# First channels of a Toeplitz convolution begun inside the preceding matmul stage, and one shared product formed once

## Chip, core and metric

The kernel runs on one core of one Trainium2 chip. The metric is the device time of one execution in microseconds. The kernel before takes 1685.09 us, the median of 3 runs (1681.9 to 1685.09).

## What is computed

Four residual layers follow one another on x, of 32 batches, 64 channels and 1024 points, in float32:

```
x = x + einsum('bct,bcd->bdt', x, W0[cond])            # L0
gate, up = lora(x, W_gate, A_gate, B_gate), lora(x, W_up, A_up, B_up)
x = x + lora(silu(gate) * up, W_down, A_down, B_down)  # L1, 1024 -> 2752 -> 1024
K = 2 * einsum('hn,hnl->hl', Ct, exp(P)).real          # L2, K is 64 x 1024
y = irfft(rfft(x, 2L) * rfft(K, 2L))[..., :L] + x * D
x = x + y * (arange(L) < length)
x = x + einsum('bct,bcd->bdt', x, W3[subj]) + bias     # L3
```

Here lora(x, W, A, B) is x W plus half of B (A x), with A and B chosen for each batch. L2 is a causal convolution over time with its own kernel for each of the 64 channels.

## The kernel before, in words

**Passes.** The 32 batches are treated in two passes (p = 0 and 1) of two chunks each (c = 0 and 1) of 512 tokens. A pass is L0, the gate and up products for 21 blocks of 128 features (`frame`), the remaining 64 features (`rest_main`, `rest_lora`, `rest_silu`, `rest_out`) with the LoRA products (`unit`), and the down product (`down`). The large products use a scheme of seven products Q1 to Q7 in place of eight block products. Each operand is split into a high part (fp32r, made by ACT) and a low part (the difference, made by DVE), and `split3` (line 1183) forms high·high, high·low and low·high, three matmuls for each 128 rows of contraction.

**The remaining features.** Gate and up of 64 features fill one 128-row tile. `rest_main(p, c)` forms W · x for chunk c in one PSUM bank. For c = 0 it takes operand plane Q1 for the lower half of the contraction (kh = 0) and Q2 for the upper. For c = 1 the lower half is the sum of planes Q1 and Q5, the upper is Q3; so the product of W's lower half with plane Q1 is formed for both chunks. At the start of the second pass the order on PE is `rest_main(1, 0)`, units 0, 1, 2, `rest_lora(1, 0)`, unit 3, `rest_main(1, 1)`, `rest_lora(1, 1)`, and then the frames.

**The down stage.** It is a list of 78 steps (`DOWN`, `ND` = 78), s = 0 to 77, in eight segments. An ordinary step loads 256 KB of weights and 256 KB of activations into a ring of 4 (`draw`), in the steps of `DIFFS` also 256 KB into `ysub` (a ring of 2) which DVE subtracts (`difference`, line 1949). Then ACT splits off the high part (`down_hi`, line 868), DVE the low part (`down_lo`, line 1937), and PE forms 12 matmuls of 512 columns. Steps 66 to 75 are the last segment's products, step 76 is a tail (20 matmuls), step 77 the LoRA part, whose operand POOL gathers (`load_adapt(1, 3)`). SP issues the loads of step s when `down_lo` of step s - 4 is done. The segments' results are added into x1 by DVE (`evac`, line 1959): in the second pass the lower half of the rows of the second chunk at steps 67 and 68 (evacuation 8), the upper half of the rows of the first chunk after step 77 (evacuation 9). x1 of the first pass lies in DRAM and is loaded back in two transfers of 2 MB, one after the loads of step 60, one (line 551) when all loads of the down stage have been issued.

**The convolution's kernel.** During the second pass's down stage the 64 x 1024 kernel K is computed; the result `ksb` is stored to DRAM by POOL (line 837).

**The convolution.** For each channel h SP loads a Toeplitz matrix `rtoep` of 128 x 1024 (512 KB, ring of 4, `load_toep`), ACT turns it round into `toep` and splits the blocks d = 0 and 1 into `toep_h` (line 1147), with DVE for `toep_l` (line 2117). POOL gathers the channel's input `ug` out of x1 (line 856), ACT and DVE split it into `u_hl` (lines 1151 and 2120). PE forms y block by block: block d multiplies input blocks 0 to 7 - d, in (8 - d)·32 columns; d = 0 and 1 take three fp32r matmuls each (line 1453), d = 2 to 7 one fp32 matmul each, which the profile counts as two (line 1456). DVE multiplies y with the mask of lengths (`yv`, line 2127) and adds it to x1 (line 2131). Before channel h PE waits for `toep_ready`, `toep_lo`, `u_lo` and for `y_done` of channel h - 2. All of this starts when evacuation 9 is done:

```
pe.wait_ge(d_ev, EV_DOWN * NP)
with pe.Fori(0, C // TRING) as g:
    for j in range(TRING):
```

**L3.** The 16 pairs of batches' weights are gathered by POOL (`wbd3`, 16 indirect DMAs, line 667) in the last steps of the down stage, and the identity is added by POOL in one instruction (line 847). At the end of the convolution ACT copies `w3hi` in one instruction (line 1155) and POOL subtracts to form `w3lo` in one instruction of 128 x 2048 (line 860).

## Time and profile before

| | |
|---|---|
| median of 3 runs | 1685.09 us (1681.9 to 1685.09) |
| the profiled execution's own time | 1679.54 us |
| its span | 1678.1 us |
| PE busy | 1639.8 us, 98% of the span |
| longest single wait of PE, before the first product of the kernel | 8.2 us |
| granted TensorE clock, mean | 0.997 of full speed |
| first pass starts, second pass starts (PE) | 8.2, 765.7 us |
| convolution starts, L3 starts (PE) | 1492.0, 1636.7 us |

The span is the time from the first to the last event of one profiled execution; its own time is 1.4 us longer. "PE busy" counts matmuls, which are pipelined, so that 98% does not say that PE is at its peak; the waits in the timeline say where it stood still. DVE is busy 75% and ACT 42% of the span.

### The profile page before, as it was taken

The numbers are of one execution on the slowest core, as the hardware profiler recorded it, in microseconds if no ns is written. First come the engines' busy times: TensorE is split into PE (matmuls) and PEld (weight loads), VectorE is DVE, ScalarE is ACT, GpSimd is POOL, SyncE is SP. The second block draws the span as 40 slices with busy tenths as digits, with TensorE's granted clock in tenths as the row PEclk, the third lists the DMA queues.
The fourth block names the chain that finished last, engine by engine and source line by source line (L and its number), as shares of the span: only waits on it lengthen the run. The fifth ranks groups of instructions, "written<-read, shape, count | busy, mean of one in ns | idle before, by whom it ended". The sixth has DMA issues, their size and how long they took to land.

```text
span 1678.1 us, 27107 instructions
## 1 busy us (share of the span) xinstructions
PE 1639.8 (98%) x8664; PEld 1407.5 (84%) x8664; DVE 1266.8 (75%) x1801; ACT 709.6 (42%) x1075; POOL 461.6 (28%) x525
## 2 busy tenths in 40 slices
PE   6899999999999999999999999999999999989998
PEld 6788888888888888888888888888887788889997
DVE  5887878777875877666777776777758988668887
ACT  5343333333333644332433333333334633346656
POOL 6234554444443010012222211122211100442230
PEclk9999999999999999999999999999999999999999
DMA  9546655445455889684333333333327787877755
GB/s 283 183 140 187 194 182 155 157 149 170 153 169 219 300 290 306 209 283 152 118 119 103 119 116 107 119 119 100 119 92 235 237 283 256 261 244 241 242 164 201
DMA packets 148090, 313.75 MB, mean 187 GB/s; under 512 B 18242, under 2 KB 42978, under 8 KB 146754
## 3 DMA queue, kind: packets, MB, share of 16 engines
q1 hardware_dynamic: 110578, 218.17, 40.2%
q0 software_dynamic: 20176, 63.43, 11.8%
q10 hardware_dynamic: 17280, 31.46, 5.0%
q8 instruction: 28, 0.46, 0.1%
q14 instruction: 28, 0.23, 0.0%
HBM read 249.78 MB, written 69.50 MB: 190 GB/s over the span
## 4 chain that ended last, share of the span: by engine, by line
PE 77%; DVE 11%; DMA 5%; issue 3%; ACT 2%; POOL 1%; SPq 1%; ACTq 0%; DVEq 0%
PE ps L1183 59%; PE ps L1456 5%; PE ps L1221 4%; PE ps L1453 3%; DVE dhl L1937 2%; DMA ysub<-act_dram 2%; DMA raw<-in_wgu 2%; POOL wbd L667 1%; PE ps L1485 1%; PE ps L1262 1%; PE ps L1260 1%; DVE draw L1949 1%; DVE xop L1838 1%; PE ps L1469 1%; PE ps L1196 1%
## 5 line engine op out<-in xcount | busy, mean ns | idle before, releaser
L1183 PE MATMUL ps<-xop,aop_a 128*128 128x512 f32 x2016 | 472.7, 390 | 0.8 <-DVE aop_a L1861 0.8
L1183 PEld LDWEIGHTS ps<-xop,aop_a 128*128 128x128 f32 x2016 | 372.9, 188 | 75.1 <-issue 1.0
L1183 PE MATMUL ps<-dhl 128*128 128x512 f32 x1680 | 386.0, 390 | 3.3 <-DVE dhl L1937 3.3
L1183 PEld LDWEIGHTS ps<-dhl 128*128 128x128 f32 x1680 | 313.7, 188 | 72.5 <-DVE dhl L1937 7.9
L1183 PE MATMUL ps<-xop,aop_b 128*128 128x512 f32 x1512 | 367.6, 392 | 5.0 <-DVE t L1891 2.9
L1183 PEld LDWEIGHTS ps<-xop,aop_b 128*128 128x128 f32 x1512 | 279.5, 189 | 60.6 <-ACT u L868 2.2
L868 ACT ACTIVATE dhl<-draw 128x1024 fp32r<-128x1024 f32 x156 | 164.9, 1060 | 240.1 <-PE ps L1183 146.0
L1937 DVE TENSOR_TENSOR dhl<-draw,dhl 128x1024 fp32r<-128x1024 f32 x156 | 189.9, 1222 | 66.0 <-ACT dhl L868 65.7
L667 POOL DMA_INDIRECT lb_raw<-in_bgu,row_b x168 | 172.6, 1027 | 72.3 <-issue 38.7
L681 POOL TENSOR_SCALAR row_b<-row_b 128x4 int32<-128x4 int32 x40 | 22.6, 565 | 528.8 <-DVE lb_hl L1878 528.8
L868 ACT ACTIVATE aop_a<-asum 128x512 fp32r<-128x512 f32 x84 | 48.6, 625 | 174.2 <-DVE asum L1853 170.4
L1861 DVE TENSOR_TENSOR aop_b<-raw,aop_b 128x512 fp32r<-128x512 f32 x84 | 59.7, 711 | 77.5 <-ACT aop_b L868 77.5
L1221 PEld LDWEIGHTS ps<-t_hl,lb_hl 128*128 128x128 f32 x672 | 97.2, 190 | 9.8
L1456 PE MATMUL ps<-ug,toep 128*128 128x192 f32 (+5 forms) x768 | 102.3, 284 | 0.0
L1456 PEld LDWEIGHTS ps<-ug,toep 128*128 128x128 f32 x768 | 101.8, 193 | 0.0
L1221 PE MATMUL ps<-t_hl,lb_hl 128*128 128x256 f32 x672 | 100.2, 282 | 0.0
L1861 DVE TENSOR_TENSOR aop_a<-asum,aop_a 128x512 fp32r<-128x512 f32 x84 | 71.6, 890 | 2.8 <-ACT aop_a L868 2.8
L1906 DVE TENSOR_TENSOR g<-ps,u 128x512 f32<-128x512 f32 x42 | 29.0, 690 | 55.1 <-PE ps L1221 55.1
L856 POOL COPY ug<-x1s 128x256 f32 x64 | 42.0, 659 | 100.2 <-PE ps L1456 93.7
L868 ACT ACTIVATE aop_a<-raw 128x512 fp32r<-128x512 f32 x84 | 52.6, 626 | 38.7 <-PE ps L1183 31.3
L981 ACT ACTIVATE g<-ps 128x512 f32<-128x512 f32 x42 | 25.1, 598 | 102.6 <-PE ps L1221 102.6
L868 ACT ACTIVATE aop_b<-raw 128x512 fp32r<-128x512 f32 x84 | 52.8, 628 | 33.7 <-PE ps L1183 31.4
(240 smaller groups left out, 2304.0 us busy)
## 6 DMA issues: line engine op xcount, KB each, us to landing
raw<-in_wgu SPq DMA_DIRECT2D x168, 256.0 KB, 3.7
draw<-act_dram SPq DMA_DIRECT2D x140, 256.0 KB, 4.5
rtoep<-k_dram SPq DMA_DIRECT2D x64, 512.0 KB, 4.5
draw<-ws_dram SPq DMA_DIRECT2D x80, 256.0 KB, 3.5
draw<-in_wd SPq DMA_DIRECT2D x76, 256.0 KB, 3.7
ysub<-act_dram SPq DMA_DIRECT2D x60, 256.0 KB, 4.4
wsum<-in_wds SPq DMA_DIRECT2D x20, 512.0 KB, 3.5
act_dram<-t ACTq DMA_DIRECT2D x40, 256.0 KB, 2.1
```

Source lines behind the costliest of these rows:

```text
L667: pool.indirect_dma_start(out=dst, out_offset=None, in_=table, in_offset=bass.IndirectOffsetOnAxis(ap=index, axis=0)).then_inc(landed, 16)
L681: pool.tensor_scalar(mine, mine, 1.0, None, ALU.add).then_inc(row_next, 1)
L856: pool.tensor_copy(ug[:, j, :, :].rearrange("p l (c b) -> p l c b", c=NCH), x1h[:, :, :, :, g * URING + j]).then_inc(ug_ready, 1)
L868: return act.activation(dst, src, ACT.Copy)
L981: act.activation(g0[:, :], ps[:, BA, :], ACT.Silu).then_inc(silu_done, 1)
L1183: ins = pe.matmul(bank, wt, r, start=start and k == 0 and n == 0, stop=stop and k == nk - 1 and n == 2, skip_group_check=True)
L1221: ins = pe.matmul(bank[:, half * HT:half * HT + HT], tile[:, hl, 4 * c + 2 * half + g, :], t_hl[:, c, g, half, :], start=False, stop=stop ...
L1453: pe.matmul(y[:, d * B:], tile[:, j, block], u_hl[:, j, part, 0:n], start=d == 0 and m == 0, stop=False)
L1456: ins = pe.matmul(y[:, d * B:], toep[:, j, block], u[:, 0:n], start=False, stop=d == KB - 1)
L1861: tt(aop(i, 1), a_source(i), f32(aop(i, 0)), ALU.subtract).then_inc(a_lo, 1)
L1906: tt(g1[:, :], ps[:, BC, :], u2[:, :], ALU.add).then_inc(ev, 1)
L1937: tt(hl[:, 1, :, :], draw[s % RAW_RING][:, :, :], f32(hl[:, 0, :, :]), ALU.subtract).then_inc(d_lo, 1)
```

## The change

**The remaining features, second pass.** `rest_main(1, 0)` is split in two. Its lower half is formed first, ACT copies the bank (the Q1 product) to `t5`, unit 0 follows on PE, and then the upper half. `rest_main(1, 1)` leaves out the Q1 product of its lower half. `rest_out(1, 1)` adds `t5` to gate and up with two additions of DVE, and `rest_silu(1, 1)` waits for the first of them.

**The convolution's first four channels.** Tiles are placed elsewhere in SBUF so that `rtoep`, `toep`, `toep_h` and `toep_l` are free to be written before the down stage ends. The load of x1's first chunk is issued after the loads of step 64. The first four `rtoep` loads are issued after the loads of steps 73, 74, 75 and 76. ACT makes `toep_h` and `toep` of channel 0 after its step 75, of channel 1 after 76, of channels 2 and 3 after 77; DVE makes `toep_l` of channel 0 after its step 76 and of the others after 77. POOL gathers the lower half of `ug` (`ug_low`) when evacuation 8 is done and the upper half after evacuation 9. PE forms blocks 4 to 7 of the four channels, which need the lower half only, right after the down stage, in four banks (0, 1, 4, 5), and then blocks 0 to 3 of each. The high and low part of channel 0's input are read out of x1 directly.

**L3.** `load_adapt(1, 3)` stands after the 12th of the 16 weight gathers. `w3hi` is made before the convolution's loop, and `w3lo` in 16 pieces of 128 x 128, one in every four channels.

The diff, cut:

```
+        (e_last, dd, kzero), at = place(at, [("e_last", [LS, 1], F32), ("dd", [LS, C], F32),
+                                             ("kzero", [C, P], F32)])
...
-        (ksb,), _ = place(first_x1, [("ksb", [LS, C, LS], F32)])
+        (ksb,), _ = place(high, [("ksb", [LS, C, LS], F32)])
...
+        FIRST_Y, FAR = (0, 1, 4, 5), KB // 2
...
@@ SP, down_loads
-                if p:
-                    sp.wait_ge(k_stored, 32)
-                    sp.dma_start(x1s[:, 0, :, :], x1_dram[0]).then_inc(x1_in, 16)
+                    if p and s == 64:
+                        sp.wait_ge(kg, KG_UV)
+                        sp.dma_start(x1s[:, 0, :, :], x1_dram[0]).then_inc(x1_in, 16)
+                    if p and s >= ND - 1 - TRING and s < ND - 1:
+                        sp.wait_ge(k_stored, 32)
+                        load_toep(s - (ND - 1 - TRING), s - (ND - 1 - TRING))
...
@@ POOL
+            pool.wait_ge(k_stored, 16)
...
             for n in range(PAIRS):
+                if n == 12:
+                    load_adapt(1, 3)
                 rows_of(wbd3[:, n, :], w3[:, :], row_w[:, PAIRS + n:PAIRS + n + 1], w3_in)
-            load_adapt(1, 3)
             pool.wait_ge(w3_in, 16 * PAIRS)
             w = wbd3[:, :, 0:P]
             pool.tensor_tensor(w, w, ident[:, :].unsqueeze(1).to_broadcast([P, PAIRS, P]),
                                ALU.add).then_inc(w3_ready, 1)
...
+            def gather_u(j, h, ls, landed):
+                pool.tensor_copy(ug[:, j, ls, :].rearrange("p l (c b) -> p l c b", c=NCH),
+                                 x1h[:, ls, :, :, h]).then_inc(landed, 1)
+            pool.wait_ge(d_ev, n_evd(1, 8, 1))
+            for j in range(URING):
+                gather_u(j, j, slice(0, FAR), ug_low)
             pool.wait_ge(d_ev, EV_DOWN * NP)
+            for j in range(URING):
+                gather_u(j, j, slice(FAR, KB), ug_ready)
+            pool.wait_ge(w3_hi, 1)
+            pool.tensor_tensor(w3lo[:, 0, :], wbd3[:, 0, 0:P], w3hi[:, 0, :].bitcast(F32),
+                               ALU.subtract).then_inc(w3_lo, 1)
+            with pool.Fori(1, C // URING) as g:
                 for j in range(URING):
                     pool.wait_ge(conv_done, g * URING + (j + 1 - URING + CREDIT_CONV))
+                    gather_u(j, g * URING + j, slice(0, KB), ug_ready)
+                pool.tensor_tensor(w3lo[:, g, :], wbd3[:, g, 0:P], w3hi[:, g, :].bitcast(F32),
+                                   ALU.subtract).then_inc(w3_lo, 1)
-            pool.tensor_tensor(w3lo[:, :, :], wbd3[:, :, 0:P], w3hi[:, :, :].bitcast(F32),
-                               ALU.subtract).then_inc(w3_lo, 1)
...
@@ ACT, rest_silu, the second pass's head and down
+                if p and c:
+                    act.wait_ge(rest_sum, 1)
+                    src = t5[0:REST, :]
...
+                    act.wait_ge(rest_first, 1)
+                    copy(t5[:, :], ps[:, REST_BANK[1][0], :]).then_inc(rest_saved, 1)
...
-                             26: [sine_v], 27: [exp_u], 29: [exp_v]})
+                             26: [sine_v], 27: [exp_u], 29: [exp_v], 75: [lambda: toeplitz(0, 0)],
+                             76: [lambda: toeplitz(1, 1)],
+                             77: [lambda: toeplitz(2, 2), lambda: toeplitz(3, 3)]})
...
@@ PE
-            def rest_main(p, c):
+            def rest_main(p, c, khs=(0, 1)):
...
+                    parts = (Q5,) if (p, c, kh) == (1, 1, 0) else x_parts(c, kh)
...
+                if p:
+                    rest_main(p, 0, (0,)).then_inc(rest_first, 1)
+                    unit(p, 0)
+                    pe.wait_ge(rest_saved, 1)
+                    rest_main(p, 0, (1,))
+                else:
+                    rest_main(p, 0)
+                    unit(p, 0)
...
+            pe.wait_ge(d_ev, n_evd(1, 8, 1))
+            for j in range(TRING):
+                pe.wait_ge(toep_ready, j + (1 + TRING))
+                pe.wait_ge(ug_low, j + 1)
+                blocks(j, FIRST_Y[j], range(FAR, KB), True, False)
+            for j in range(TRING):
+                pe.wait_ge(toep_lo, j + (1 + TRING))
+                pe.wait_ge(u_lo, j + 1)
+                near(j, FIRST_Y[j], False)
+                pe.wait_ge(ug_ready, j + 1)
+                blocks(j, FIRST_Y[j], range(SPLIT, FAR), False, True).then_inc(conv_done, 1)
+            with pe.Fori(1, C // TRING) as g:
...
@@ DVE
+                if p and c:
+                    dve.wait_ge(rest_done, 2 * p + c + 1)
+                    tt(t5[0:REST, :], ps[0:REST, REST_BANK[p][c], :], t5[0:REST, :], ALU.add).then_inc(rest_sum, 1)
+                    tt(u3[0:REST, :], up, t5[REST:P, :], ALU.add).then_inc(rest_sum, 1)
...
+                        63: [kernel_rows], 74: [mask_of_lengths], 76: [lambda: toep_low(0, 0)],
+                        77: [lambda: toep_low(1, 1), lambda: toep_low(2, 2), lambda: toep_low(3, 3)]})
...
+            for h in range(TRING):
+                if h + 2 < TRING:
+                    u_low(h + 2, h + 2)
+                else:
+                    conv_lo(h + 2, (h + 2) % TRING)
+                conv_out(h, h, FIRST_Y[h])
```

The order on PE at the start of the second pass, from the LoRA step of the first pass's down stage to the first frame, before (`whl` holds the split weights of the remaining features, in 512 columns, and of the units, in 256):

```order
L1373 MATMUL ps<-t_hl,dhl_102 128x256 x16
L1183 MATMUL ps<-xop,whl 128x512 x24
L1183 MATMUL ps<-xop,whl 128x256 x84
L1221 MATMUL ps<-t_hl,lr_hl 128x256 x8
L1183 MATMUL ps<-xop,whl 128x256 x36
L1183 MATMUL ps<-xop,whl 128x512 x36
L1221 MATMUL ps<-t_hl,lr_hl 128x256 x8
L1183 MATMUL ps<-xop,aop_a 128x512 x36
```

and in the changed program:

```order
L1422 MATMUL ps<-t_hl,dhl_102 128x256 x16
L1229 MATMUL ps<-xop,whl 128x512 x12
L1229 MATMUL ps<-xop,whl 128x256 x24
L1229 MATMUL ps<-xop,whl 128x512 x12
L1229 MATMUL ps<-xop,whl 128x256 x60
L1267 MATMUL ps<-t_hl,lr_hl 128x256 x8
L1229 MATMUL ps<-xop,whl 128x256 x36
L1229 MATMUL ps<-xop,whl 128x512 x24
```

Unit 0's 24 matmuls now stand between the two halves of the first chunk's product, and the second chunk's product has 24 matmuls in place of 36.

SP's queue in the last steps of the second pass's down stage, from the loads of step 73 on, before:

```order
L532 DMA draw_97<-in_wd 128x512
L536 DMA draw_97<-act_dram 128x512
L501 DMA ysub_104<-act_dram 128x512
L532 DMA draw_98<-in_wd 128x512
L536 DMA draw_98<-act_dram 128x512
L501 DMA ysub_103<-act_dram 128x512
L532 DMA draw_99<-in_wd 128x512
L536 DMA draw_99<-act_dram 128x512
L501 DMA ysub_104<-act_dram 128x512
L524 DMA draw_96<-in_wd 128x512 x2
L551 DMA x1s<-x_dram 128x4096
L632 DMA rtoep<-k_dram 128x1024 x4
```

and in the changed program, from the end of step 73's loads on:

```order
L515 DMA ysub_104<-act_dram 128x512
L453 DMA rtoep<-k_dram 128x1024
L546 DMA draw_98<-in_wd 128x512
L550 DMA draw_98<-act_dram 128x512
L515 DMA ysub_103<-act_dram 128x512
L453 DMA rtoep<-k_dram 128x1024
L546 DMA draw_99<-in_wd 128x512
L550 DMA draw_99<-act_dram 128x512
L515 DMA ysub_104<-act_dram 128x512
L453 DMA rtoep<-k_dram 128x1024
L538 DMA draw_96<-in_wd 128x512 x2
L453 DMA rtoep<-k_dram 128x1024
```

Two of the four Toeplitz loads now stand ahead of the last `ysub` load, and x1's load is gone from here.

POOL's queue at the end of the down stage, before:

```order
L667 DMA wbd_150<-in_w,row_w 128x129 x16
L667 DMA draw_97<-in_bd,row_d 128x512 x2
L847 TENSOR_TENSOR wbd_150<-wbd_150,ident 128x16x128
L853 UNCONDITIONAL_BRANCH
```

and in the changed program:

```order
L676 DMA wbd_150<-in_w,row_w 128x129 x12
L676 DMA draw_97<-in_bd,row_d 128x512 x2
L676 DMA wbd_150<-in_w,row_w 128x129 x4
L858 TENSOR_TENSOR wbd_150<-wbd_150,ident 128x16x128
L865 COPY ug<-x1s 128x128 x8
L876 TENSOR_TENSOR w3lo<-wbd_150,w3hi 128x128
```

Four weight gathers now come after the LoRA step's gather, and the half gathers of `ug` stand behind the addition of the identity, which waits for all sixteen.

## Rows read from the trace of the kernel before

**Rows 1.** Page, section 1: busy time and share of the span of each engine
```profile
PE 1639.8 (98%) x8664; PEld 1407.5 (84%) x8664; DVE 1266.8 (75%) x1801; ACT 709.6 (42%) x1075; POOL 461.6 (28%) x525
```

**Rows 2.** Waits of PE, whole run: us in total, times, longest
```profile
PE ps L1453 <- DVE u_hl L2120: 4.2, 1, 4.2
...
PE ps L1453 <- DVE yv L2127: 2.0, 1, 2.0
PE ps L1221 <- DVE lr_hl L1749: 1.9, 1, 1.9
```

**Rows 3.** Timeline of PE, start of the second pass: start us, us, instruction
```profile
765.69 8.50 PE L1183 MATMUL ps<-xop,whl 128*128 128x512 f32 x48
774.42 3.14 PE L1183 MATMUL ps<-xop,whl 128*128 128x256 f32 x24 [0.23 <-DVE whl L1745]
...
784.36 1.21 PE L1221 MATMUL ps<-t_hl,lr_hl 128*128 128x256 f32 x8 [1.94 <-DVE lr_hl L1749]
...
798.87 8.35 PE L1183 MATMUL ps<-xop,aop_a 128*128 128x512 f32 x36
807.05 0.64 PE L1257 MATMUL ps<-act_rest,ad_hl 128*128 128x256 f32 x4
```

**Rows 4.** Timeline of DVE in the same stretch
```profile
767.60 0.42 DVE L1745 TENSOR_TENSOR whl<-wraw,whl 128x256 fp32r<-128x256 f32 x1
...
795.33 0.69 DVE L1861 TENSOR_TENSOR aop_a<-asum,aop_a 128x512 fp32r<-128x512 f32 x1
...
801.28 0.69 DVE L1800 TENSOR_TENSOR act_rest<-u,act_rest 64x512 fp32r<-64x512 f32 x1
```

**Rows 5.** Timeline of PE, end of the down stage and start of the convolution
```profile
1485.61 2.17 PE L1373 MATMUL ps<-t_hl,dhl 128*128 128x256 f32 x16 [0.74 <-DVE dhl L1937]
1491.97 0.50 PE L1453 MATMUL ps<-u_hl,toep_h 128*128 128x256 f32 x2 [4.20 <-DVE u_hl L2120]
...
1500.16 0.48 PE L1453 MATMUL ps<-u_hl,toep_h 128*128 128x256 f32 x2
...
1500.92 1.58 PE L1456 MATMUL ps<-ug,toep 128*128 128x192 f32 x12
1502.34 0.48 PE L1453 MATMUL ps<-u_hl,toep_h 128*128 128x256 f32 x2
```

**Rows 6.** Windows: us, PE PEld DVE ACT POOL busy, PEclk, DMA share, GB/s
```profile
1465.00:1470.00 5.00, 5.00 (x24) 4.14 (x23) 3.53 (x4) 1.69 (x3) 3.90 (x4) 1.00 1.03 362
1494.00:1496.00 2.00, 2.00 (x11) 2.00 (x10) 0.38 (x2) 1.36 (x4) 0.18 (x1) 0.50 1.04 213
1500.00:1560.00 60.00, 60.00 (x498) 60.00 (x497) 49.80 (x111) 40.20 (x83) 18.41 (x28) 1.00 0.71 238
```

**Rows 7.** Timeline of all engines around the end of the down stage
```profile
1470.72 0.69 DVE L1949 TENSOR_TENSOR draw<-draw,ysub 128x512 f32<-128x512 f32 x1 [0.59 <-DMA ysub<-act_dram]
1471.33 1.22 DVE L1937 TENSOR_TENSOR dhl<-draw,dhl 128x1024 fp32r<-128x1024 f32 x1
...
1475.73 0.95 POOL L667 DMA_INDIRECT draw<-in_bd,row_d  x1 [0.30 <-issue]
...
1478.95 4.21 POOL L847 TENSOR_TENSOR wbd<-wbd,ident 128x2048 f32<-128x2048 f32 x1 [2.28 <-DMA wbd<-in_w,row_w]
...
1483.23 1.06 ACT L868 ACTIVATE dhl<-draw 128x1024 fp32r<-128x1024 f32 x1 [7.19 <-DMA draw<-in_bd,row_d]
...
1486.93 2.36 DVE L1959 TENSOR_TENSOR x1s<-ps,x0r 128x1024 f32<-128x1024 f32 x2 [1.38 <-PE ps L1373]
```

**Rows 8.** Page, section 6: loads, KB each, median us from issue to landing
```profile
rtoep<-k_dram SPq DMA_DIRECT2D x64, 512.0 KB, 4.5
```

**Rows 9.** Timeline of POOL, DVE and PE near the convolution's end
```profile
1627.96 4.39 POOL L860 TENSOR_TENSOR w3lo<-wbd,w3hi 128x2048 fp32r<-128x2048 f32 x1 [2.57 <-ACT w3hi L1155]
1628.24 4.39 DVE L2120 TENSOR_TENSOR u_hl<-ug,u_hl 128x256 fp32r<-128x256 f32 x1
...
1633.11 0.47 PE L1453 MATMUL ps<-u_hl,toep_h 128*128 128x256 f32 x2 [1.99 <-DVE yv L2127]
```

139 lines of the change are left out of this document (80 added, 59 removed).

## The prediction

> **What bounds the kernel now.** I read the busy times first: PE is busy for 98% of the span, no other engine for more than 75% [rows 1]. So a microsecond is won where PE gets less work or where one of its few waits goes. The list of PE's waits comes next [rows 2]: the 4.2 us ahead of the convolution, 2.0 us within it and 1.9 us at the head of the second pass are of interest here. The timeline then says what stands around each. At the head of the second pass PE runs through, but for short waits [rows 3]. Around the end of the down stage PE does its LoRA step at 1485.61, waits 4.20 us for evacuation, gather and splits, and starts channel 0 at 1491.97 [rows 5]. Channel 4 starts at 1502.34. The steady period is 1502.34 - 1500.16 = 2.18 us [rows 5], so four channels should take 8.72 us, but the first four took 10.37: 1.65 us more, and the granted clock stands at 0.50 in 1494 to 1496 [rows 6], that is at 1.2 GHz, after PE had stood still for 0.74 and 4.20 us with one short step between. From 1500 to 1560 it is 1.00, PE never idle. The last place is near the convolution's end: POOL's `w3lo` takes 4.39 us, and a subtraction of DVE beside it also takes 4.39 us; PE waits 1.99 us [rows 9].
>
> **Term 1, the remaining features.** 36 matmuls of 512 columns take 807.05 - 798.87 = 8.18 us [rows 3], 0.227 us each. Twelve fall away: -2.7 us. PE is the engine that bounds there, if its operands are ready earlier too. Frame 0's second operand is ready at 795.33 + 0.69 = 796.0, its first one subtraction earlier, 795.4; PE would be there at 798.87 - 2.9 = 796.0 [rows 3, 4]. That is 0.6 us of room, so I count the term in full; if DVE slips, Q1's wait is what is late next. Unit 0 begins 12 matmuls (2.7 us) earlier, at 768.4, and its first half of weights is ready at 767.60 + 0.42 = 768.0 [rows 4]: 0.4 us of room. Unit 1's weights, for which PE waited 0.23 us [rows 3], are now made behind the second half of the product: -0.2. The 1.94 us for `lr_hl` hang on unit 1's end and stay. Added: one copy on ACT under unit 0 (3 us of cover), and two additions on DVE in `rest_out`, as large as the one of 0.69 us in [rows 4]. Its result is ready at 801.28 + 0.69 = 802.0 and PE takes it at 807.05 [rows 3, 4]: 5.1 us of cover, of which 1.4 are used; without that cover they would cost 1.4. Term 1: **-2.9 us**.
>
> **Term 2, from the down stage to channel 4.** The LoRA step waited 0.74 us because its gather, issued at 1475.73, landed at 1483.23, 7.5 us later, behind x1's 2 MB and four Toeplitz loads [rows 5, 7]. Both now stand elsewhere and the gather stands four places earlier: the wait goes, PE ends the step at 1487.78 - 0.74 = 1487.0. The six fp32 blocks of a channel take 1502.34 - 1500.92 = 1.42 us [rows 5], 0.24 each; four of them for four channels are 3.8 us. They need neither evacuation 9 nor a split, so PE works until 1490.8. Evacuation 9 takes 2.36 us from 1486.93 [rows 7], now from 1486.2 to 1488.6; then ACT and DVE split channel 0, read from x1 directly; for 1024 columns they take 1.06 and 1.22 us [rows 7], for these 256 no more: ready by 1490.9 at the latest, just when PE wants it. The other blocks take 8.72 - 3.8 = 4.9 us: PE is through at 1495.7. Channel 4 has one more condition, y of channel 2. DVE works 49.80 us for 111 instructions, four to a channel, so 1.8 us per channel [rows 6]; from channel 0's end (1490.8 + 1.2 = 1492.0) it has a bit over two channels' worth of work before that y, 4.1 us: 1496.1. Channel 4 starts there in place of 1502.34: **-6.2 us**, made of 0.74, 4.20 and 1.65 less 0.4 for DVE.
>
> **Term 3, w3lo.** The subtraction in one piece holds DVE for 4.39 us, DVE comes late to the mask of y, and PE waits 1.99 us for it [rows 9]. That wait goes: **-2.0 us**. The subtraction is now done in 16 pieces of 4.39 / 16 = 0.27 us; DVE idles 60.00 - 49.80 = 10.2 us in some 27 channels [rows 6], 0.37 us per channel, 1.5 us for every piece. So they are hidden. Against this speaks the Trainium skill, "SBUF — State Buffer", section "SBUF: two separate sides": DVE and GpSimd share a port pair as an exclusive lock, and one of them blocks for the other's whole instruction. The two 4.39 us rows agree. Read strictly, it makes every piece a stop of DVE, and if DVE had no room the sum would have up to 4.1 us more; the idle time says that it has.
>
> **Terms that cost.** (a) The identity's addition on POOL (4.21 us) began when the last weight gather had landed, 1478.95 [rows 7]. Now POOL issues twelve gathers, waits for step 73's low part (done at 1470.72 - 0.59 = 1470.1 [rows 7]), issues two for the LoRA step and then four. At 0.95 + 0.30 us each that is 1477.6, landing 1480 if quick, 1484.1 if as slow as the row at 1483.23 (6.5 us from the issue's end). The addition ends at 1484.2 to 1488.3, the first half gather (128 columns, 4.39 / 16 by [rows 9]) 0.3 later, and PE asks for it at 1487.0. Cost 0 to 1.6 us. The slow landing came with 4 MB ahead, which are gone; I take 0.5. (b) Two Toeplitz loads of 512 KB stand ahead of the last `ysub` load, at a time when the DMA engines are already full (share 1.03 at 362 GB/s in 1465 to 1470 [rows 6]). Each is 0.52 MB / 362 GB/s = 1.45 us; the last `ysub` (DVE waited 0.59 us for it, until 1470.72 [rows 7]) comes up to 2.9 us later. The low part of step 74 follows it, to 1471.33 + 1.22 = 1472.55 [rows 7]. PE wants that at 1484.87 (the LoRA step without its wait) less 44 matmuls of 0.227 us for steps 74 to 76, 1474.9: 2.3 us of room. Cost 0 to 0.6 us at the bandwidth seen; were one load to hold its successor for its whole landing of 4.5 us [rows 8], 2.2. I take 0.5, nearest to the reckoning by bandwidth. The load of x1 after step 64 has no row at its new place; its twin after step 60 made PE no wait in the timeline, so 0, at worst 1. What is inserted on ACT stands in its idle time, 7.19 us before its last split alone [rows 7].
>
> **Sum.** -2.9 - 6.2 - 2.0 + 0.5 + 0.5 = -10.1 us. Against the profiled execution's own 1679.54 us this gives 1669.4. The median of the runs shown lies 5.5 us higher, at 1685.09, the lowest run at 1681.9; I subtract from the median: **1675.0 us**.
>
> **Rivals.**
> - *POOL late.* The identity's addition ends after 1488 and PE stands still again. For it: POOL waits for step 73 with nothing else to do. Against: a gather is free to land sooner. Price 2 to 4 us (1.6 of waiting, the slow clock's 1.65 if it returns): 1678. Chance 0.16.
> - *The loads collide.* Steps 73 to 76 wait for `ysub` or `draw` at 2 to 4 us in all. For: DMA share 1.03. Against: two of the four Toeplitz loads stand behind the last `ysub`. 1678. Chance 0.12.
> - *The far blocks don't keep the clock.* They are narrow (128 to 32 columns); if the clock falls to 1.2 GHz as after the old gap, 1.65 us come back: 1676.7. Against: the steady convolution with blocks as narrow runs at 1.00 [rows 6]. The Trainium skill, "TensorE: Matmul & The Clock Gate", section "Part 1: The HAM clock gate", has the low clock as the default and activity as what lifts it. Chance 0.06.
> - *The pieces of w3lo bind DVE.* By that exclusive lock, up to 15 x 0.27 = 4.1 us: 1679. Chance 0.06.
> - *The shared product is hidden.* Frame 0 waits for its operands instead, so the change doesn't do what it says there: +2.7 us, 1677.7. Against: 0.6 us of room. Chance 0.06.
> - *Slower than before.* The Toeplitz loads run in order with the down stage's own, and every one holds back the next step's by its 4.5 us [rows 8]: 4 x 4.5 - 2.3 of room = 15.7 us, 1690.7. It decides from a total delay of about 12 us on. Against: such a load moves in 1.45 us at the rate seen. Chance 0.03.
>
> **Numbers.** The forecast (within 1.5 us of the sum) has 0.51. A measurement of this kernel can tell about 0.2%, 3.4 us. All rivals but the last leave a gain of 6 us or more, so only two or three of them together come within 0.2%: faster 0.89, same 0.08, slower 0.03. The range goes down to 1668.0 (both costs at zero make a gain of 11.1 us, and from the lowest run of 1681.9 that is 1670.8; 2 to 3 us more if channel 4 comes at 1495.7 and the other short waits at the second pass's head, 1.94 us among them, shrink) and up to 1680.5 (one rival in full and part of another).
>
> **What would show it.** From the second pass's first matmul to its first frame it is 30.3 us in place of 33.2 [rows 3], with no wait longer than 0.5 us ahead of unit 0 and none ahead of the frame. PE's wait of 4.2 us is gone from the list; the LoRA step has no wait; the granted clock is 1.00 throughout 1480 to 1500; channel 4 starts 8.5 to 9.5 us after the LoRA step's end in place of 14.6. The 1.99 us wait at `yv` is gone, and no DVE instruction of the convolution is over 1 us. It would be wrong if PE waits for `toep` or `ug` at the first far block (POOL), for `dhl` at steps 73 to 77 (loads), or if the loop's period rises above 2.18 us.

## Result and the profile after

| | before | after |
|---|---|---|
| median | 1685.22 us (1681.9 to 1693.24, 19 runs) | 1681.36 us (1679.87 to 1689.21, 19 runs) |
| ratio after / before | | 0.998, 95% interval 0.9971 to 0.999 |
| profiled execution's own time, span | 1679.54, 1678.1 us | 1685.92, 1684.2 us |
| first matmul of the second pass | 765.69 | 772.11 |
| from there to the first frame | 33.18 | 31.48 |
| first frame to the LoRA step | 686.74 | 688.61 |
| LoRA step to channel 4 | 16.73 | 12.19 |
| channel 4 to channel 63 | 130.77 | 135.30 |

The change gains 3.9 us, 0.2%, where 10.1 were forecast. The two profiled executions can't be laid over each other from their start: the one of after reaches the second pass 6.4 us later, in code that the change doesn't touch. The other kernels of this study have the same first pass and reach it between 765.89 and 771.29. So I compare stretches of the second pass. The execution of before that was profiled was a quick one, 5.7 us under its median and below all the 19 runs of the table, that of after 4.6 us over its own: a difference of a few tenths of a microsecond between two such stretches needs a row that explains it. The page's busy row of after, against [rows 1], shows where to look: PE is as full as before (98%), and DVE is busy 18 us longer with two more instructions.

```profile
PE 1645.9 (98%) x8652; PEld 1411.3 (84%) x8652; DVE 1284.7 (76%) x1803; ACT 709.1 (42%) x1076; POOL 482.5 (29%) x544
```

PE's waits after (us in total, times, longest) stand against [rows 2]: 4.2 us at `u_hl` and one of 2.0 at `yv` are gone. The wait at `yv` is now 0.9 us in five short ones, though, and `lr_hl` is where it was.

```profile
PE ps L1267 <- DVE lr_hl L1828: 1.9, 1, 1.9
...
PE ps L1499 <- DVE yv L2215: 0.9, 5, 0.2
...
PE ps L1499 <- ACT toep L1098: 0.7, 1, 0.7
PE ps L1507 <- DVE x1s L2046: 0.4, 1, 0.4
```

**Head of the second pass.** PE's timeline after, against [rows 3]:

```profile
772.11 11.40 PE L1229 MATMUL ps<-xop,whl 128*128 128x512 f32 x72
...
790.31 1.69 PE L1267 MATMUL ps<-t_hl,lr_hl 128*128 128x256 f32 x8 [1.95 <-DVE lr_hl L1828]
791.80 11.00 PE L1229 MATMUL ps<-xop,whl 128*128 128x256 f32 x60
```

The twelve matmuls are gone. But the eight small ones behind the wait of 1.95 us take 1.69 us, where they took 1.21. The windows of 2 us (us, busy time of PE, PEld, DVE, ACT, POOL, then PEclk) show the granted clock at 0.50, 1.2 GHz:

```profile
788.00:790.00 2.00, 0.37 (x4) 0.16 (x2) 1.91 (x4) 0.72 (x2) 0.00 (x0) 1.00 0.77 283
790.00:792.00 2.00, 1.69 (x9) 1.69 (x10) 1.60 (x5) 0.00 (x0) 0.00 (x0) 0.70 0.08 31
792.00:794.00 2.00, 2.00 (x12) 2.00 (x11) 1.27 (x3) 0.59 (x1) 0.00 (x0) 0.50 0.00 0
```

Part of what the head gains is given back 15.5 us behind its end, inside frame 0, where PE waits for DVE's sum `t`:

```profile
819.08 3.06 PE L1229 MATMUL ps<-xop,aop_b 128*128 128x512 f32 x12 [0.73 <-DVE t L1978]
```

All twelve kernels of this study that form the shared product once have this wait, of 0.53 to 1.59 us (0.92 in the mean). The kernel before and experiment 2, which form it twice, don't.

**End of the down stage.** Against [rows 5]: the LoRA step starts without a wait, the far blocks (blocks 4 to 7, line 1507) follow it 0.44 us late, and the 4.20 us are gone. New is a wait for `dhl` at 1482.10.

```profile
1482.10 5.73 PE L1229 MATMUL ps<-dhl 128*128 128x512 f32 x24 [0.56 <-DVE dhl L2024]
...
1492.20 2.07 PE L1422 MATMUL ps<-t_hl,dhl 128*128 128x256 f32 x16
1494.72 3.73 PE L1507 MATMUL ps<-ug,toep 128*128 128x128 f32 x32 [0.44 <-DVE x1s L2046]
1498.28 0.48 PE L1499 MATMUL ps<-u_hl,toep_h 128*128 128x256 f32 x2
...
1504.39 0.47 PE L1499 MATMUL ps<-u_hl,toep_h 128*128 128x256 f32 x2 [0.72 <-ACT toep L1098]
```

What stands behind the first two waits is in DVE's and POOL's timelines, against [rows 7]: DVE now waits 3.04 and 1.76 us for the last two `ysub`, and POOL's identity addition ends at 1494.23, 11 us later than before; the second pass as a whole runs 6.4 us later. The row of 0.44 us names DVE's `x1s`, but POOL's first half gather follows the addition and ends at 1494.57, 0.15 us before PE starts.

```profile
1476.62 0.69 DVE L2036 TENSOR_TENSOR draw<-draw,ysub 128x512 f32<-128x512 f32 x1 [3.04 <-DMA ysub<-act_dram]
...
1480.21 0.69 DVE L2036 TENSOR_TENSOR draw<-draw,ysub 128x512 f32<-128x512 f32 x1 [1.76 <-DMA ysub<-act_dram]
...
1490.00 4.23 POOL L858 TENSOR_TENSOR wbd<-wbd,ident 128x2048 f32<-128x2048 f32 x1 [2.64 <-DMA wbd<-in_w,row_w]
```

The row at 1504.39, the start of channel 4, names ACT's `toep` as what ended its wait of 0.72 us. That is the `toep` of channel 6, which happens to be the latest event of that semaphore; channel 4's own was ready at 1501.01. What PE waited for is `yv`, the product y of channel 2, which ends at 1504.24:

```profile
1500.18 0.83 ACT L1098 ACTIVATE toep<-rtoep 128x768 f32<-128x768 f32 x1
...
1503.47 0.83 ACT L1098 ACTIVATE toep<-rtoep 128x768 f32<-128x768 f32 x1
1503.83 0.41 DVE L2215 TENSOR_TENSOR yv<-ps,mask 128x256 f32<-128x256 f32 x1
```

PE starts 0.15 us after that y, the same distance as behind y of channel h - 2 in every channel from 9 to 61. In the traces of experiments 1 and 5 the row of this wait names `yv`.

**The channels.** This is where the gain went. Before, PE starts a channel every 2.18 us, 58 times in a row behind channel 4 (as the two in [rows 5]), and the last one after 4.33, with the wait of [rows 9]. After, it does so four times and then every 2.48, 2.24, 2.24 and 2.25 us or so, in turn. Windows of 60 us inside the loop, first before, then after: PE is no longer full (59.15), and DVE does 105 instructions in more time (56.58 us) than 111 took (50.02).

```profile
1510.00:1570.00 60.00, 60.00 (x498) 60.00 (x497) 50.02 (x111) 40.06 (x83) 17.72 (x27) 1.00 0.73 242
```
```profile
1510.00:1570.00 60.00, 59.15 (x473) 58.61 (x473) 56.58 (x105) 37.69 (x80) 27.28 (x33) 1.00 0.68 229
```

Which of them got longer is in the groups by line, from 1505 to 1625 (busy us, mean ns of one, idle before). Before:

```profile
L2131 DVE TENSOR_TENSOR x1s<-x1s,yv 128x256 f32 x55 | 42.0, 764 | 7.2
L2127 DVE TENSOR_TENSOR yv<-ps,mask 128x256 f32<-128x256 f32 x56 | 23.8, 425 | 13.2 <-PE ps L1456 11.3
L2120 DVE TENSOR_TENSOR u_hl<-ug,u_hl 128x256 fp32r<-128x256 f32 x55 | 22.9, 416 | 0.0
L2117 DVE TENSOR_TENSOR toep_l<-rtoep,toep_h 128x256 fp32r<-128x256 f32 x55 | 22.7, 413 | 0.0
...
L856 POOL COPY ug<-x1s 128x256 f32 x56 | 36.7, 655 | 85.4 <-PE ps L1456 85.4
```

After:

```profile
L1811 DVE TENSOR_TENSOR toep_l<-rtoep,toep_h 128x256 fp32r<-128x256 f32 x53 | 40.0, 755 | 0.0
L2219 DVE TENSOR_TENSOR x1s<-x1s,yv 128x256 f32 x51 | 39.5, 774 | 6.7
L2204 DVE TENSOR_TENSOR u_hl<-ug,u_hl 128x256 fp32r<-128x256 f32 x52 | 24.7, 476 | 0.0
L2215 DVE TENSOR_TENSOR yv<-ps,mask 128x256 f32<-128x256 f32 x52 | 21.4, 411 | 0.0
...
L865 POOL COPY ug<-x1s 128x256 f32 x52 | 47.7, 917 | 65.0 <-PE ps L1507 65.0
```

`toep_l` (of `conv_lo`, the low part of the Toeplitz matrix) went from 413 to 755 ns and POOL's gather from 655 to 917, each with the shape it had. DVE's four operations sum to 2.02 us a channel before and to 2.42 after, and its idle time ahead of y is gone: before, y began 0.04 to 0.13 us behind the end of its channel on PE, after it is 1.3 us at channel 4 and 1.6 to 1.9 from channel 8 on. One channel of after, DVE and then POOL, shows how they lie: the gather starts 0.24 us after DVE's addition into `x1s`, is still there when `toep_l` comes, and both are long.

```profile
1628.39 0.76 DVE L2219 TENSOR_TENSOR x1s<-x1s,yv 128x256 f32 x1
1629.06 0.78 DVE L1811 TENSOR_TENSOR toep_l<-rtoep,toep_h 128x256 fp32r<-128x256 f32 x1
1629.76 0.41 DVE L2204 TENSOR_TENSOR u_hl<-ug,u_hl 128x256 fp32r<-128x256 f32 x1
1630.10 0.41 DVE L2215 TENSOR_TENSOR yv<-ps,mask 128x256 f32<-128x256 f32 x1
```
```profile
1628.63 0.93 POOL L865 COPY ug<-x1s 128x256 f32 x1 [1.33 <-PE ps L1507]
```

Before, the gather falls beside y instead, which reads PSUM and only one operand from SBUF (its last 0.2 us meet the addition), and neither is much longer for it. The Trainium skill, "SBUF — State Buffer", section "Who interferes with whom", says that a DVE instruction with two SBUF inputs contends with a GpSimd instruction that reads SBUF, one with at most one doesn't: the rows agree for y (425 ns beside the gather, 411 away from it) and for `toep_l`. The lock as the prediction used it, with one engine standing still for the other's whole instruction, doesn't come out of these rows: one after the other the addition, the gather and `toep_l` of the rows above would take 0.76 + 0.65 + 0.41 = 1.82 us, and from the start of the first to the end of the last they took 1.45.

### The profile page after: what moved, and what is told of

It reads as the page before. It is cut to its first block, busy times and chain, and to the rows that moved or that the text cites. A ratio compares the mean times of both kernels' runs of the same rounds, so it can differ in the third digit from the quotient of the medians.

```text
span 1684.2 us, 27102 instructions
## 1 busy us (share of the span) xinstructions
PE 1645.9 (98%) x8652; PEld 1411.3 (84%) x8652; DVE 1284.7 (76%) x1803; ACT 709.1 (42%) x1076; POOL 482.5 (29%) x544
## 4 chain that ended last, share of the span: by engine, by line
PE 74%; DVE 14%; DMA 5%; issue 4%; ACT 2%; DVEq 0%; SPq 0%; POOL 0%; ACTq 0%; POOLq 0%
PE ps L1229 60%; PE ps L1267 4%; DMA ysub<-act_dram 3%; DVE dhl L2024 2%; DVE toep_l L1811 2%; PE ps L1242 2%; DMA raw<-in_wgu 2%; PE ps L1559 1%; DVE u_hl L2204 1%; PE ps L1507 1%; PE ps L1311 1%; PE ps L1309 1%; DVE yv L2215 1%; PE ps L1416 1%; DVE draw L2036 1%
## 5 line engine op out<-in xcount | busy, mean ns | idle before, releaser
L676 POOL DMA_INDIRECT lb_raw<-in_bgu,row_b x168 | 176.6, 1051 | 73.9 <-issue 38.6
L1507 PE MATMUL ps<-ug,toep 128*128 128x128 f32 (+5 forms) x768 | 101.5, 282 | 0.4 <-DVE x1s L2046 0.4
L865 POOL COPY ug<-x1s 128x256 f32 (+1 forms) x68 | 58.0, 859 | 70.9 <-PE ps L1507 70.6
L676 POOL DMA_INDIRECT draw<-in_bd,row_d x16 | 19.2, 1198 | 166.6 <-DVE dhl L2024 163.2
```

Of the source, the lines that this page charges most:

```text
L676: pool.indirect_dma_start(out=dst, out_offset=None, in_=table, in_offset=bass.IndirectOffsetOnAxis(ap=index, axis=0)).then_inc(landed, 16)
L865: pool.tensor_copy(ug[:, j, ls, :].rearrange("p l (c b) -> p l c b", c=NCH), x1h[:, ls, :, :, h]).then_inc(landed, 1)
L1507: ins = pe.matmul(y[:, d * B:], toep[:, j, d * P:(d + 1) * P], u[:, 0:(KB - d) * B], start=start and d == ds[0], stop=stop and d == ds[-1] ...
```

## Experiments

Each experiment's ratio is to runs of the kernel before taken beside it, with medians of 1686.18 us (experiments 1 to 4), 1683.81 (5, 7, 8 and the first of 9), 1684.44 (the first of 6, the last two of 9) and 1685.62 (the second of 6). The changed kernel wasn't run again beside them, and these medians of one kernel differ by 2.4 us among themselves, so a difference between two experiments is good to a microsecond or two, and stretches of the traces say more.

Theory A: the change starts channel 4 so early that DVE is behind PE from there on (theory A in the expectations calls it a channel behind). POOL's gather is released by PE, so it then falls beside other operations of DVE than before; the two lengthen each other, and DVE never makes up its delay. Theory B: the 16 pieces of `w3lo` are too much for DVE and POOL.

**1. `w3lo` in one piece again, in the changed kernel**

```diff
-                pool.tensor_tensor(w3lo[:, g, :], wbd3[:, g, 0:P], ...
...
+            pool.wait_ge(w3_hi, 1)
+            pool.tensor_tensor(w3lo[:, :, :], wbd3[:, :, 0:P], ...
```

> The changed kernel with w3lo again in one instruction of 128 x 2048 behind the convolution's loop. In the changed kernel the loop's period is 2.24 us for three channels and 2.48 for the fourth, and channel 4 to channel 63 takes 135.3 us in place of 130.8 before. Theory A, DVE has become the loop's bound, because the fast start leaves it a channel behind PE, where POOL's gather of ug falls on its two-operand instructions: the period stays at 2.24 us for all channels, and near the end the one piece costs DVE its 4.4 us in full, so channel 4 to 63 takes about 59 x 2.24 + 4.4 = 136.5 us, no gain. Theory B, the pieces of w3lo alone are what makes the loop slow: the period is 2.18 us and channel 4 to 63 takes 130.8 us, 4.5 us faster than the changed kernel.

Measured: 1683.55 us (10 runs), ratio to before 0.9984 (0.997 to 0.9998). Without any piece in the loop the periods still rise to 2.23 to 2.26 us from channel 9 on, and the single subtraction then costs PE more than it did before the change (2.0):

```profile
PE ps L1497 <- DVE yv L2213: 4.4, 2, 3.9
```

B falls: the base period of 2.24 comes without pieces. The pieces add only the fourth period's 2.48, and beat the single subtraction by 3.5 us from channel 4 to 63 (135.3 against 138.8).

**2. The pieces in the kernel before**, with `w3hi` made ahead of the loop

```diff
+                pool.wait_ge(w3_hi, 1)
+                pool.tensor_tensor(w3lo[:, g, :], wbd3[:, g, 0:P], ...
...
-            pool.tensor_tensor(w3lo[:, :, :], wbd3[:, :, 0:P], ...
```

> The kernel before with one part of the change alone: w3hi made ahead of the loop and w3lo in 16 pieces, one in every four channels. Theory A: DVE is in phase there, the pieces fall into its idle time of 0.37 us per channel, the period stays 2.18 us and the stop of 2.15 us at channel 63 is gone: 2 us faster than before. Theory B: every fourth period is about 0.25 us longer, 15 x 0.25 = 3.8 us, and the whole is 1 to 2 us slower than before.

Measured: 1681.01 us (10 runs), ratio 0.9971 (0.9958 to 0.9983). From channel 2 on all periods are 2.18 us, the last one too. So the third term of the forecast was right for the kernel before: there the pieces are hidden, although each takes 0.64 to 0.79 us and not the 0.27 that the forecast had. The median gains more (5 us) than the 2.15 that the last period gives; the rest I can't place.

**3. PE waits once, ahead of channel 4, for y of channel 3**

```diff
+            pe.wait_ge(y_done, CREDIT_Y + TRING)
             with pe.Fori(1, C // TRING) as g:
```

> The changed kernel with one more wait of PE ahead of channel 4: y of channel 3 must be done, not only that of channel 2. So DVE is no longer a channel behind when the loop begins. Theory A (DVE out of phase): channel 4 starts some 2 us later, the period is 2.18 us from then on also beside the pieces of w3lo, channel 4 to 63 takes 128.6 to 129 us, and the whole is about 4.5 us faster than the changed kernel. Theory B (the pieces alone): every fourth period is still some 0.25 us longer, and the whole is no faster than the changed kernel by over 1 us.

Measured: 1676.57 us (10 runs), ratio 0.9948 (0.9935 to 0.996). A wait added to the engine that bounds the kernel makes it faster, by 4.8 us if the medians are compared (1681.36 for the changed kernel); in its trace the stretch from the LoRA step to channel 63 is 2.8 us shorter (144.7 against 147.5), and the head, where the clock held, 1.5 us. PE's timeline and a window (PEclk behind POOL's busy time) show what it pays: 3.02 us, and the clock at 0.50 behind it. From channel 5 on every period is 2.18 us, beside the pieces too.

```profile
1499.05 0.47 PE L1499 MATMUL ps<-u_hl,toep_h 128*128 128x256 f32 x2 [3.02 <-DVE yv L2216]
...
1500.10 2.93 PE L1507 MATMUL ps<-ug,toep 128*128 128x192 f32 x12
```
```profile
1500.00:1502.00 2.00, 2.00 (x10) 2.00 (x10) 0.00 (x0) 0.00 (x0) 0.00 (x0) 0.50 0.90 293
```

**4. Four banks of PSUM in the loop**: PE waits for y of channel h - 4

```diff
-                    pe.wait_ge(y_done, h + (1 + CREDIT_Y - 2))
-                    near(j, j % 2, True)
+                    pe.wait_ge(y_done, h + (1 + CREDIT_Y - TRING))
+                    near(j, FIRST_Y[j], True)
...
```

> The changed kernel with the four banks of the first channels used in the whole loop, so that PE waits for y of channel h - 4 and not h - 2. If PE were held only by the bank that is not yet free (a theory C), the period goes back to 2.18 us and the whole is 6 us faster. Theory A: DVE's own work per channel is the bound while it is out of phase, so PE waits for u_lo or toep_lo instead; the period stays near 2.24 us, unless the new meeting place of POOL's gather and DVE's instructions happens to be a better one.

Measured: 1675.45 us (5 runs), ratio 0.9936 (0.9915 to 0.9958). The periods are 2.18, 2.27, 2.30 and 2.20 in turn, about 2.23 in the mean. DVE is still behind; the gather now meets the addition into `x1s` (1.05 us in the mean, in place of 0.77) more than `toep_l`. More banks make the loop less sensitive, they don't remove the collision.

**5. The gather gated by DVE's place**: the direct test of A, no wait on PE

```diff
                     pool.wait_ge(conv_done, g * URING + (j + 1 - URING + CREDIT_CONV))
+                    pool.wait_ge(u_lo, g * URING + (j - 1))
                     gather_u(j, g * URING + j, slice(0, KB), ug_ready)
```

> The changed kernel with one wait added on GpSimd, in the loop over channels 4 to 63: the gather of channel h also waits until VectorE has formed the low part of channel h-2's inputs, that is, until VectorE stands before its product y of channel h-4. Theory A (lost phase: the gather falls beside VectorE's toep_l instead of beside its y, the two hold each other up, and so VectorE, a channel behind, never catches up): the gathers take 0.65 us again, toep_l about 0.41, the periods of PE return to 2.18 us within some ten channels without any wait added on PE, also beside the pieces of w3lo; channel 4 to 63 near 129.5 us instead of 135.3, and the median 1675 us (1672 to 1677), ratio to the kernel before 0.994. Theory B (VectorE has too much work per channel with w3lo's pieces beside it, wherever the gather falls): the periods stay at 2.24 and 2.48 us and the median at 1681 us. If the gather instead becomes late (a third possibility), PE waits for toep_ready's or u_lo's chain in every channel and the time is over 1685 us.

Measured: 1675.03 us (4 runs), ratio 0.9936 (0.9913 to 0.996). From channel 4 on every period is 2.18 us; channel 4 to 63 takes 128.6 us in place of 135.3. One more wait on POOL, nothing else, and the groups by line from 1505 to 1625 read as before the change again (four operations of DVE: 2.09 us):

```profile
L2220 DVE TENSOR_TENSOR x1s<-x1s,yv 128x256 f32 x56 | 44.9, 802 | 7.4
L1812 DVE TENSOR_TENSOR toep_l<-rtoep,toep_h 128x256 fp32r<-128x256 f32 x56 | 25.4, 453 | 0.0
...
L865 POOL COPY ug<-x1s 128x256 f32 x56 | 36.3, 647 | 74.4 <-PE ps L1508 62.4 <-DVE u_hl L2205 12.0
```

From channel 4 to channel 11 DVE's products y are 2.02 us apart in the mean instead of 2.18: it catches up, and from channel 13 on y begins 0.04 to 0.13 us behind PE as before the change. POOL's 12.0 us of waiting for DVE (`u_hl`) all fall in that phase; later no gather waits for DVE.

**6. The gather put in the bad place, DVE in phase.** Experiment 3's kernel, with one of two waits more on POOL: for DVE's addition of channel h - 4 into `x1s`,

```diff
+                    pool.wait_ge(x2_done, g * URING + (j + 1 - URING + CREDIT_Y))
```

> The kernel in phase (PE waits for y of channel 3 before channel 4, all periods 2.18 us) with one wait added on GpSimd: the gather of channel h also waits until VectorE has added channel h-4 into x1s, so that the gather falls beside VectorE's toep_l and u_low again, although VectorE starts the loop in phase. Theory A (where the gather falls sets how long it and VectorE's operations take): the gather takes 0.88 us or more, toep_l 0.6 to 0.8 us, and within some ten channels the periods rise to 2.24 us and to 2.4 to 2.5 beside the pieces of w3lo: channel 4 to 63 in 134 to 136 us, median 1680 to 1682 us. Theory B (only the late start of VectorE matters, not the place of the gather): the periods stay at 2.18 us and the median at 1676.5 us.

or for its product y of that channel, so that the gather begins with the addition (theory C: only a kernel that enters the loop with DVE late stays slow, wherever the gather falls):

```diff
+                    pool.wait_ge(y_done, g * URING + (j + 1 - URING + CREDIT_Y))
```

> As the kernel with the late gather, but GpSimd's gather of channel h waits for VectorE's product y of channel h-4 instead of its add into x1s, so that it begins with that add, VectorE in phase at the loop's start. In the changed kernel the gather begins some 0.25 us after the add does. The late gather showed that a gather that meets u_low (0.88 us where they meet) costs VectorE 0.47 us in two channels of three, and yet the periods held. Theory A (where the gather begins decides, and the worst place is beside the add, where both it and toep_l are held up in every channel): gather 0.85 us or more, toep_l 0.75, periods of 2.24 us and 2.45 to 2.5 beside the pieces, channel 4 to 63 near 135 us, median 1680 to 1682 us. Theory C (the loss in the changed kernel needs PE to start a channel by y of channel h-2 as it ends and the gather by PE, a loop that holds itself once VectorE is late; a kernel that starts in phase doesn't enter it): periods stay at 2.18 us, the median at 1676.5 us, with the gather or the add lengthened in some channels.

Measured: the first 1676.7 us (5 runs), ratio 0.9957 (0.9942 to 0.9972); the second 1683.0 us (11 runs), ratio 0.9984 (0.9975 to 0.9993). From the first, groups by line from 1505 to 1625:

```profile
L2206 DVE TENSOR_TENSOR u_hl<-ug,u_hl 128x256 fp32r<-128x256 f32 x55 | 37.2, 676 | 0.0
L1813 DVE TENSOR_TENSOR toep_l<-rtoep,toep_h 128x256 fp32r<-128x256 f32 x55 | 22.9, 417 | 0.0
...
L865 POOL COPY ug<-x1s 128x256 f32 x55 | 42.6, 775 | 73.5 <-DVE x1s L2221 68.4 <-PE ps L1508 5.1
```

and from the second:

```profile
L1813 DVE TENSOR_TENSOR toep_l<-rtoep,toep_h 128x256 fp32r<-128x256 f32 x52 | 40.5, 779 | 0.0
...
L865 POOL COPY ug<-x1s 128x256 f32 x52 | 56.3, 1083 | 58.4 <-DVE yv L2217 58.4
```

The first was a miss of mine: the gather does collide, with `u_low` (the row `u_hl`), and yet all periods from channel 6 on are 2.18 us. What seems to decide is the sum. DVE's four operations make 2.26 us a channel there, 2.41 in the second kernel and 2.42 in the changed one. In the changed kernel a sum of 2.42 goes with a mean period of 135.30 / 59 = 2.29 us, so about 0.13 us of the sum lies over neighbours; 2.26 makes 2.13, under PE's 2.18, and 2.41 makes 2.28, over it. This is an estimate, and the overlap isn't the same everywhere: with four banks (experiment 4) a sum of 2.40 went with 2.23. The second kernel starts in phase, its DVE needs 2.21 to 2.25 us a channel and 2.43 to 2.52 beside a piece from the start, PE runs at 2.18 for 14 channels until the lead is used up, and then follows DVE: 2.24, 2.24, 2.24, 2.48. That is the changed kernel's loop, made from the place of the gather alone. Theory C falls.

**7. The first part alone, in the kernel before**

```diff
-                rest_main(p, 0)
-                unit(p, 0)
+                if p:
+                    rest_main(p, 0, (0,)).then_inc(rest_first, 1)
+                    unit(p, 0)
+                    pe.wait_ge(rest_saved, 1)
+                    rest_main(p, 0, (1,))
...
```

with the copy on ACT and the two additions on DVE as in the change.

> The kernel before with the first part of the change alone: the remaining features' first product of the second pass formed once. Theory A (12 matmuls of 0.224 us less, plus what of PE's waits beside them goes): the head from the first matmul of the remaining features to the first frame's takes 30.0 us where the clock holds and 31.5 where it falls, against 33.2 before, and the median is 1682.5 us (1681.5 to 1684), 1.7 to 3.2 us under the kernel before. Rival (the product is hidden by another wait of the head, so that its removal is given back by the first frame): head 33 us, no difference. The rest of the program is the kernel before's: LoRA step of the down stage waits 0.74 us, channels with a period of 2.18 us and a last one of 4.33.

Measured: 1681.0 us (10 runs), ratio 0.9984 (0.9972 to 0.9997); head 30.01 us, clock 1.00. The head is 3.17 us shorter, so the product isn't hidden there. But 15.7 us behind the first frame's start PE waits 0.91 us for `t`, which the kernel before doesn't, so 2.3 us are left. DVE forms `t` behind the sums of frame 1's weights; counted from the second pass's start, their load reached ACT 1.9 us earlier than before, DVE began `t` 1.6 us earlier, and PE came there 3.0 us earlier.

**8. `t_unit(0)` of the second pass ahead of unit 2's low parts**, in the changed kernel

```diff
+                else:
+                    t_unit(p, 0)
                 for kh in range(2):
                     unit_lo(p, 2, kh)
-                t_unit(p, 0)
+                if first:
+                    t_unit(p, 0)
```

> The changed kernel with VectorE's t_unit(0) of the second pass put ahead of unit 2's low parts, as nothing else: it tests the wait of 1.94 us for lr_hl's low half in the head, after which the granted clock fell to 0.50 in some executions. Theory A (that wait costs itself and, where the clock falls, 1.5 us more): the wait falls from 1.95 to some 0.4 us, the granted clock stays at 1.00 in the head, and the head from the first matmul of the remaining features to the first frame's takes 28.5 us instead of 30.0 (clock held) or 31.5 (clock fallen): median 1679 us (1677.5 to 1680.5). Rival (unit 2's low parts are then late, and PE waits for them instead): the wait moves to the unit's matmuls, the head stays at 30 to 31.5 us and the median at 1681 us. The loop over channels keeps its periods of 2.24 and 2.48 us by both.

Measured: 1678.26 us (6 runs), ratio 0.9971 (0.9955 to 0.9986). The head is 28.01 us, the wait for `lr_hl` is gone, the clock stays at 1.00; the loop keeps its 2.24 and 2.48. In the changed kernel DVE stood 3.42 us idle ahead of unit 2's low parts and did `t_unit` behind them; here 1.54 us of it are left.

**9. Together.** The gate, four banks and `t_unit(0)` first:

> The changed kernel with three edits together: the gather's wait of the kernel with the gated gather, four banks of PSUM in turn in the whole channel loop (PE waits for y of channel h-4 instead of h-2), and t_unit(0) ahead of unit 2's low parts. Theory A: periods of 2.18 us from channel 4 on without a wait at its start, channel 4 to 63 in 129 us, and the head 28.5 us: median 1671.5 us (1669 to 1674), ratio to the kernel before 0.992. Theory B (pieces of w3lo load VectorE too much): four banks only smooth it, mean period 2.23 us as before with four banks, median 1674 us.

The gate and `t_unit(0)` first, two banks:

> The changed kernel with two edits: the gather's added wait and t_unit(0) ahead of unit 2's low parts, with the change's two banks of PSUM in the channel loop left as they are. Theory A (phase): the periods return to 2.18 us as with the gate alone, channel 3 to 4 takes 2.3 us instead of the 1.8 of the combined kernel, the head 28.0 us; median 1673.5 us (1671 to 1675.5), within 0.7 us of the combined kernel: the four banks were worth 0.5 us. Rival: the four banks did part of the work of the gate, and this kernel is at 1675 us or more.

The same, with the four Toeplitz loads issued together after step 76:

```diff
-                    if p and s >= ND - 1 - TRING and s < ND - 1:
+                    if p and s == ND - 2:
                         sp.wait_ge(k_stored, 32)
-                        load_toep(s - (ND - 1 - TRING), s - (ND - 1 - TRING))
+                        for j in range(TRING):
+                            load_toep(j, j)
```

> The gate and t_unit(0) first, and the four Toeplitz loads issued together when step 76 of the down stage stands, instead of one at each of steps 73 to 76. Theory A (the wait of 0.45 to 0.56 us for dhl at step 75 comes from toep_low and the mask beside the down stage's low parts on VectorE, or from the loads' descriptors): if it is the loads, this wait falls to under 0.15 us and the median to 0.4 us under the kernel with gate and t_unit alone. Rival: it is VectorE's own work, the wait stays, and the loads, which take 4.5 us to land, make toep_low of channel 0 late, so that VectorE's last low parts and with them the LoRA step wait 1 to 4 us: the median is 1 to 4 us higher.

Measured: 1673.54 us (4 runs), ratio 0.9928 (0.9905 to 0.9951); 1670.86 us (6 runs), ratio 0.992 (0.9903 to 0.9937); 1672.14 us (6 runs), ratio 0.9925 (0.9912 to 0.9938). All have periods of 2.18 us and a head of 28.0 us. The intervals overlap, so the simplest, with two banks and the loads where the change put them, is the version to take: 13.6 us under the kernel before in its own comparison. No run shows that four banks add anything once the gate is there. PE's timeline of that kernel at the head:

```profile
769.05 11.40 PE L1230 MATMUL ps<-xop,whl 128*128 128x512 f32 x72
...
785.26 1.21 PE L1268 MATMUL ps<-t_hl,lr_hl 128*128 128x256 f32 x8
...
797.04 3.14 PE L1230 MATMUL ps<-xop,aop_a 128*128 128x512 f32 x13
```

Of the loads, the last two waits of DVE for `ysub` tell most. With the loads as the change has them:

```profile
1468.93 0.69 DVE L2037 TENSOR_TENSOR draw<-draw,ysub 128x512 f32<-128x512 f32 x1 [2.75 <-DMA ysub<-act_dram]
...
1472.48 0.69 DVE L2037 TENSOR_TENSOR draw<-draw,ysub 128x512 f32<-128x512 f32 x1 [1.72 <-DMA ysub<-act_dram]
```

with the loads after step 76:

```profile
1468.43 0.69 DVE L2038 TENSOR_TENSOR draw<-draw,ysub 128x512 f32<-128x512 f32 x1 [0.63 <-DMA ysub<-act_dram]
1471.07 0.69 DVE L2038 TENSOR_TENSOR draw<-draw,ysub 128x512 f32<-128x512 f32 x1 [0.81 <-DMA ysub<-act_dram]
```

So the loads do delay `ysub`, and PE's wait for `dhl` there (0.15 us in the one, none in the other) comes from them. It is too small to show in the time: 0.4 us less were expected, and the median is 1.3 us higher, with intervals that overlap.

## Why the prediction was wrong

**Term 1 (-2.9), right for the head, short of what follows it.** The head shrinks by 33.18 - 30.01 = 3.17 us where the clock holds (experiments 3 to 7). In the profiled execution after it shrinks by 1.70 only, since the clock fell behind the wait of 1.95 us; the same occurred in experiment 1 (head 31.48) and, in the kernel before's code, in experiment 2 (34.69 in place of 33.18). It is a matter of the execution, not of the change: 1.5 us when it happens. That the wait "stays" I had right; that its clock is in play I missed, since in the trace of before it was at 1.00. What the term lacked is frame 0: it looked for DVE's room at the frame's first operands (0.6 us) and not at `t`, 15.5 us on. There 0.5 to 1.6 us of the gain go again, 0.73 in the profiled execution after, so of the rival "the shared product is hidden" a part did come.

**Term 2 (-6.2, with costs (a) and (b) of 0.5 each), nearly right.** From the LoRA step, with its wait of 0.74 us, to channel 4 it was 17.47 us, now 12.19: -5.28, where -6.2 and (a) make -5.7. The far blocks waited 0.44 us, which is (a). The other 0.4 us is in two sizes: the blocks of the four channels took 3.56 + 5.39 = 8.95 us where I had 8.7, and channel 4's wait for y of channel 2, which I had foreseen at 0.4 us, was 0.72. The clock stayed at 1.00. The wait of 0.56 us for `dhl` is (b). But from the first frame to the LoRA step's start, without that step's own wait, the three kernels with the old down stage take 686.0 to 687.6 us, 686.7 in the mean, and the eleven with the new one 687.5 to 690.7, 688.8 in the mean. Of these 2.1 us, 0.6 are the wait for `t` of term 1 (one of the three has it too), 1.0 are waits for `dhl`, 3.5 us in all against 2.5, where my (b) had 0.5, and 0.5 I can't place. Only the `dhl` wait at the last segment follows from the moved loads by a row of its own; what makes the others longer stays open.

**Term 3 (-2.0), the step that failed: +4.5 measured, an error of 6.5 us.** The step read "DVE idles 0.37 us per channel, 1.5 us for every piece. So they are hidden", from windows of the kernel before. Experiment 2 shows it true there. But DVE's 1.8 us per channel is not a property of its work: it held for a DVE in phase with PE, its y beside the gather. Term 2 itself took that away. It let channel 4 start at the very moment at which y of channel 2 was ready (0.15 us behind it, where before it was 1.56), and so let PE into the loop with no lead of DVE left. Term 2 of the prediction says itself that channel 4 waits for DVE, and the step from there to the loop wasn't taken. The gather, released by PE, then fell beside the addition and `toep_l`, and DVE's four operations grew from 2.02 to 2.42 us. I priced the lock by the pieces alone (the rival at 1679, "pieces of w3lo bind DVE", chance 0.06) and not by the gather, which meets DVE in each of 60 channels. The piece itself was mis-sized too, 0.59 to 0.83 us in the loop where 4.39 / 16 gave 0.27. That rival had place and sign right, and the mechanism wrong, as experiment 1 shows. The text's own list had "the loop's period rises above 2.18 us" among what would prove it wrong, and that is the line that did.

**The sum.** -3.2 (or -1.7, by the clock) + 0.7 for `t` - 5.3 + 0.6 + 4.5 = -2.7 to -1.2 us. Behind channel 63 the trace after is 0.45 us shorter than before, which makes -3.1 to -1.6, less what the down stage loses beyond it. The medians say -3.9, with an interval of 1.7 to 4.9, so the two meet only in its lower part. That the profiled second passes differ by 0.3 us only (912.4 and 912.1) is those two executions: one without and one with the clock's fall, and the quick down stage of the first. With the third term as the gate makes it (128.6 against 130.77: -2.2) the sum is -9.4 for a clock that holds, and experiment 5 measured 8.8 under the kernel before (1683.81 - 1675.03; by its ratio's interval 6.7 to 14.6). So the forecast is about that of the change plus one wait on POOL. The other rivals: POOL late and colliding loads cost 0.4 and 0.6 us, not 2 to 4; the far blocks kept the clock; the shared product was hidden for 0.5 to 1.6 us of its 2.7; nothing made it slower than before.
